# A decoder layer on one core: the minimum inside ELU made by ScalarE as Relu of the negated sum

**Profile.** One profiled execution on the slowest core, in us unless ns is written; L12 is line 12 of the kernel. 1 busy time (PEld: TensorE's weight loads), 2 busy tenths in 40 slices (PEclk: granted clock), 3 DMA queues, 4 the chain that ended last, 5 costly groups with the idle time before them and its releaser, 6 DMA issues.

```text
span 1410.9 us, 23940 instructions
## 1 busy us (share of the span) xinstructions
PE 1209.4 (86%) x7630; PEld 888.3 (63%) x7630; DVE 982.7 (70%) x4037; ACT 704.3 (50%) x1308; POOL 642.1 (46%) x658
## 2 busy tenths in 40 slices
PE   6989979977999999999999999998999988755554
PEld 3564655764676678567766776677677765643443
DVE  6653324449768986898689769976997686477454
ACT  2232125424456775676468647764776486533000
POOL 1000000000255754665366546564657465777776
PEclk9999999999999999999999999999999999977777
DMA  9013010000265654665466546564646465766765
GB/s 352 2 44 139 1 49 0 1 19 1 62 182 150 179 193 132 177 188 152 132 179 181 154 131 186 151 175 133 178 139 197 129 181 147 205 194 192 204 201 168
DMA packets 68289, 196.89 MB, mean 140 GB/s; under 512 B 12273, under 2 KB 23889, under 8 KB 67538
## 3 DMA queue, kind: packets, MB, share of 16 engines
q0 software_dynamic: 51536, 169.06, 41.7%
q1 hardware_dynamic: 15362, 22.23, 4.5%
q10 hardware_dynamic: 1280, 4.20, 1.2%
HBM read 189.15 MB, written 2.10 MB: 136 GB/s over the span
## 4 chain that ended last, share of the span: by engine, by line
PE 51%; DVE 25%; ACT 10%; issue 5%; DMA 4%; POOL 3%; DVEq 2%; POOLq 0%; ACTq 0%
PE ps L1568 17%; PE ps L1870 9%; PE ps L1597 7%; PE ps L1830 6%; DVE nmx L1091 5%; DVE region L931 5%; DMA region<-in_table,experts 3%; ACT T L489 3%; PE ps L1591 3%; POOL region L308 3%; PE ps L1852 3%; DVE T L1133 2%; ACT T L495 2%; DVE topi L1141 2%; PE ps L1902 2%
## 5 line engine op out<-in xcount | busy, mean ns | idle before, releaser
L308 POOL DMA_INDIRECT region<-in_table,experts x640 | 635.3, 993 | 672.2 <-issue 425.9
L1870 PE MATMUL ps<-region 128*128 128x256 f32 x1260 | 317.8, 405 | 75.1 <-DVE region L952 44.8
L1870 PEld LDWEIGHTS ps<-region 128*128 128x128 f32 x1260 | 248.4, 203 | 152.4 <-ACT region L452 51.8
L931 DVE CUSTOM_DVE_ANT_0 region<-region,xc 128x256 f32<-128x256 f32 x640 | 235.4, 422 | 64.9 <-DMA region<-in_table,experts 61.6
L1091 DVE TENSOR_REDUCE nmx<-ps 128x1 f32<-128x1024 f32 x128 | 156.5, 1223 | 99.9 <-PE ps L1830 96.6
L495 ACT ACTIVATE T<-ps 128x1024 f32<-128x1024 f32 x128 | 130.2, 1017 | 127.4 <-PE ps L1597 127.3
L1597 PE MATMUL ps<-ident,T 128*128 128x128 f32 x1088 | 149.1, 282 | 39.3 <-ACT T L489 36.7
L452 ACT ACTIVATE region<-ident,hdot 128x128 f32<-128x128 f32 x560 | 173.3, 389 | 15.8 <-DVE hdot L941 14.5
L489 ACT ACTIVATE T<-ps,nmx 128x1024 f32<-128x1024 f32 x128 | 142.5, 1113 | 75.5 <-DVE nmx L1091 74.5
L1597 PEld LDWEIGHTS ps<-ident,T 128*128 128x128 f32 x1088 | 120.1, 143 | 94.6 <-ACT T L489 56.5
L1830 PE MATMUL ps<-kT,T 64*128 64x512 f32 x256 | 145.4, 648 | 17.9 <-ACT T L489 10.4
(11 more groups left out here) (203 smaller groups left out, 1602.1 us busy)
## 6 DMA issues: line engine op xcount, KB each, us to landing
region<-in_table,experts POOLq DMA_INDIRECT x640, 3.7
qT_swap<-T ACTq DMA_DIRECT2D x16, 256.0 KB, 3.7
w2ox<-in_ctx SPq DMA_DIRECT2D x1, 2048.0 KB, 14.1
region<-in_Wff SPq DMA_DIRECT2D x1, 2048.0 KB, 7.9
vecs<-in_vecs POOLq DMA_DIRECT2D x1, 1152.0 KB, 8.0
T<-in_x SPq DMA_DIRECT2D x1, 1024.0 KB, 5.6
region<-in_WkT SPq DMA_DIRECT2D x1, 1024.0 KB, 8.3
T<-in_Wk SPq DMA_DIRECT2D x1, 1024.0 KB, 10.3
```

Source lines behind the costliest of these rows:

```text
L308: pool.indirect_dma_start(rows[:, slot, :], None, a["table"], bass.IndirectOffsetOnAxis(experts[:, g * TOPK + i:g * TOPK + i + 1], 0)).the ...
L931: ins = dve.tensor_tensor_reduce(rows[:, slot, 0:D], rows[:, slot, 0:D], xc[:], 1.0, 0.0, ALU.mult, ALU.add, hdot[:, j:j + 1])
L1870: pe.matmul(expert_sum, rows[:, slot, 0:P], rows[:, slot, D:2 * D], start=False, stop=(j == NE - 1), skip_group_check=True).then_inc(rows_ ...
```

**Timings so far.**

- time, median of 3 runs (lowest to highest): 1413.94 us (1412.51 to 1418.18)
- the profiled execution: time, span: 1412.68 us, 1410.9 us
- granted TensorE clock, mean: 0.961 of full
- busy: TensorE, its weight loads: 1209.4 us (86%), 888.3 us (63%)
- busy: VectorE, ScalarE, GpSimd: 982.7 us (70%), 704.3 us (50%), 642.1 us (46%)
- chain that ended last, by engine: TensorE 51%, VectorE 25%, ScalarE 10%, issue 5%, DMA 4%, GpSimd 3%
- the bias sum (L1025), x8: 1222 ns each
- the minimum (L1027), x8: 1228 ns each
- ELU's exponential (L393), x8; table loads charged to its line, x5: 1008 ns; 1283 ns
- `elu_join` (L1032), x8: 1225 ns each

**Computes.**

```python
out1 = _layernorm(x + attn_out, ln1_g, ln1_b)
h = jax.nn.elu(out1 @ W1 + b1)          # 1024 rows x 1024
ffn_out = h @ W2 + b2
return _layernorm(out1 + ffn_out, ln2_g, ln2_b)
...
# x = p for p > 0, exp(p) - 1 otherwise; the kernel makes it as
# max(exp(min(p, 0)) - 1, p)
```

**Change tried.** ScalarE makes r = Relu(-p) from the sum p in SBUF into the PSUM bank, and then exp(-r), with a semaphore of its own between the two. As -Relu(-p) = min(p, 0), the result is the same. VectorE's `elu_parts` keeps the bias sum alone and signals it directly; `elu_join` is as before.

```diff
-        f1_ps, elu_in, elu_exp, f1_sb, f2_ps = (sem(n) for n in ("f1_ps", "elu_in", "elu_exp", "f1_sb", "f2_ps"))
+        f1_ps, elu_in, elu_neg, elu_exp, f1_sb, f2_ps = (
+            sem(n) for n in ("f1_ps", "elu_in", "elu_neg", "elu_exp", "f1_sb", "f2_ps"))
...
             def elu_exponential(t):
                 if real(t):
                     act.wait_ge(elu_in, t + 1)
-                    act.activation(ps[:, 3, :], ps[:, 3, :], ACT.Exp).then_inc(elu_exp, 1)
+                    act.activation(ps[:, 3, :], pre_a, ACT.Relu, scale=-1.0).then_inc(elu_neg, 1)
+                    act.wait_ge(elu_neg, t + 1)
+                    act.activation(ps[:, 3, :], ps[:, 3, :], ACT.Exp, scale=-1.0).then_inc(elu_exp, 1)
...
             def elu_parts(t):
                 if real(t):
                     dve.wait_ge(f1_ps, t + 1)
-                    link(dve.tensor_tensor(pre_a.rearrange("p (f n) -> p f n", f=FC),
-                                           ps[:, 3, :].rearrange("p (f n) -> p f n", f=FC), spread(b1c[:], P), ALU.add))
-                    dve.tensor_scalar(ps[:, 3, :], pre_a, 0.0, None, ALU.min).then_inc(elu_in, 1)
+                    dve.tensor_tensor(pre_a.rearrange("p (f n) -> p f n", f=FC),
+                                      ps[:, 3, :].rearrange("p (f n) -> p f n", f=FC), spread(b1c[:], P),
+                                      ALU.add).then_inc(elu_in, 1)
```

**Predicted.** The bound was taken as a chain through VectorE, ScalarE and TensorE's product with W2. 5 x 1.0 - 3 x 0.2 gave 4.4 us slower, taken as 3.5 us for slack and gathers: 1417.5 us, range 1411 to 1423.

**Outcome.** About level: a run takes 0.29% more time than it did.

The changed kernel took 1417.24 us (median of 20 runs, 1413.79 to 1422.03), the kernel before 1412.78 us beside it (20 runs, 1409.92 to 1418.35). The ratio is 1.0029, with a 95% interval of 1.0017 to 1.0041: slower by about 4.1 us. The profiled execution of the changed kernel has a span of 1413.7 us, the one of before 1410.9 us.

What follows compares the result with a forecast made beforehand.

Steps and rivals of the forecast that it cites:

- The load stands directly ahead of the exponential, behind functions that need no table: On ScalarE after the GELU: the table load falls between Relu and Exp, in the chain, ending at 1075.05.
- The join starts 1.0 us later in the tiles with a load: VectorE's join in five tiles: starts at 1076.10 in place of 1075.09, 1.0 us later in each.
- The saved VectorE pass is lost in idling: VectorE after its head maximum: stands idle until the join, so the 1.23 us removed per tile is lost.
- TensorE waits for the join 6 times, 3.8 us in all: Ahead of the product with W2, kernel before: these waits put the join's end on the path or within a few tenths.
- slack that the prediction had left unsized: Ahead of the product with W2: some tiles have slack, part of the step from 4.4 us to 3.5 us.
- 0.2 us earlier in the three tiles without a load, -0.6 us: VectorE's join in three tiles: starts 0.2 us earlier in each, entered as - 3 x 0.2.
- Waits for gathered rows absorb some: At the waits for gathered rows: part of the delay is absorbed, with slack taking 4.4 us to 3.5 us.
- The stronger way to slower: The late join also pushes later heads and row gathers: about 1.8 us lost each turn, kernel 1423 us.
- The rival to the other side: On ScalarE: the load goes ahead of Relu, where it is hidden; kernel 1412 us, chance 2 in 10.

Runs made afterwards that it cites:

- two loads in the chain: The changed kernel with a one-column ScalarE Sqrt, which needs its own table, between Relu and Exp in five tiles: 1433.87 us, ratio 1.0121 to the kernel before.

**Why the prediction was right, and which of its steps were off.**

The main cause of the measured outcome: the automatic table load for the exponential, 1.28 us, had been hidden beside VectorE's passes, and Relu pulled it behind the wait for VectorE's sum, into the chain, in five of the eight tiles. In the changed kernel the load begins 2.30 us after the start of the sum in place of 0.34 us. With the load alone moved back ahead of Relu, by an exponential of one column ahead of the wait, the kernel took 1414.80 us, ratio 1.000 (0.9983 to 1.0018) to the kernel before, against 1.0029 (1.0017 to 1.0041) for the change. With the load alone made late in the kernel before, by a copy of one column behind the wait, it took 1422.43 us, ratio 1.0049 (1.0028 to 1.0070).

Point by point:

- **The load stands directly ahead of the exponential, behind functions that need no table: right.** It was read off a ScalarE copy in the kernel before that ran after a GELU without a load. Relu behaved the same in all five tiles. The Trainium skill, page "ScalarE: Activation LUTs", section "Table sets: the hidden batching unit", says that cheap functions such as relu and copy are in every set; this trace agrees, as Relu ran after the GELU with no load before it. The same page, section "What ACT_TABLE_LOAD costs", gives a load 1.28 us and a drain of some 1.38 us on top. The 1.28 us are what these traces show; the drain is not seen between these instructions, since Relu ended at 1074.64, the load ran from 1074.66 to 1075.94 and the exponential began at 1075.95. Here the measurement decides: about 1.3 us in all.
- **The join starts 1.0 us later in the tiles with a load: right.** Measured 4.63 us in place of 3.60 us from sum to join, 1.03 us, the same in all five.
- **The saved VectorE pass is lost in idling: right.** VectorE had 9.8 us less to do, and waited for the exponential 16.4 us in place of 2.1 us. With Relu left out altogether the kernel took 1410.40 us, ratio 0.9971: the spared pass gains when nothing takes its place in the chain.
- **TensorE waits for the join 6 times, 3.8 us in all: misread.** The row in the profile of the kernel before adds the weight load's waits (2.3 us, 3 times) to the matmul's (1.6 us, 3 times) of the same three products. So the join was on the path in three tiles only (2, 6 and 7), and in tiles 3, 4 and 5 the product started 0.40, 0.62 and 0.44 us after the join was done, against 0.05 us in tiles 6 and 7. That is the slack that the prediction had left unsized; the cost there was 0.69, 0.46 and 0.65 us, against 1.03 us in tiles 6 and 7, together 3.9 us of the predicted 5 x 1.0.
- **0.2 us earlier in the three tiles without a load, -0.6 us: mis-sized.** It came to -0.2 us. Tile 2 gained 0.25 us. In tile 0 the join started 0.24 us earlier, from 3.60 to 3.36 us after the sum, but the product did not (6.24 us in both). In tile 1 ScalarE was still busy when the sum was ready, and the product started 0.07 us later.
- **Waits for gathered rows absorb some: open.** The delays at the product add up to 3.7 us, and the ratio is worth 4.1 us, with 2.4 to 5.8 us as its bounds, so by the times nothing need be absorbed. The profiled executions hint at a little. From tile 3's sum to tile 7's the changed kernel took 547.7 us against 545.8 us, 1.9 us more, although its products for tiles 3 to 6 had started 2.8 us later in all; and between the sums of tiles 5 and 6 VectorE waited 0.8 us for gathered rows in place of 2.1 us. Behind tile 7's sum it was 2.0 us longer, of which that tile's product explains 1.0 us. This is one execution of each, so no size can be given.

The prediction's 3.5 us was 5.0 us for the late joins, less 0.6 us for the early ones, less 0.9 us for slack and gathers together. The starts of the product show 5.2, less 0.2, less 1.3 us of slack, or 3.7 us. The mechanism was right, but that the sum is so close is in part luck, as the errors of its terms nearly cancel.

The stronger way to slower that was named, 1.8 us in each turn through later heads and gathers, did not occur: that would be 9 us in five turns, the ratio is worth 5.8 us at most, and the product started 1.03 us later at most in a tile. The rival to the other side, a load that goes ahead of Relu and is hidden, did not occur by itself either. Its price of 1412 us was also too low, as the load ends 1.62 us after the sum's start and the sum is ready after 1.22 us: made to go ahead by the one-column exponential, it gave a join 3.83 us after the sum's start, later than the 3.60 us of the kernel before, and 1414.80 us.

**What to carry to other kernels.**

When work moves to ScalarE, look at which table stands before and after it: an operation that needs no table, put between a GELU and an exponential, moves the automatic load behind whatever that operation waits for. A load that stands ahead of the wait is hidden as far as the wait lasts, and an exponential of one column (0.20 us) in front of the wait keeps it there. What outlasts the wait still counts: with Relu left out the load ended 0.41 us after the sum, and VectorE stood idle 0.35 us ahead of the join. And taking a pass off one engine was worth nothing here, as the engine then waited for the one that took it over: sum up the chain between the two, with the loads in it, not the busy times.

**What the runs showed that was not expected.**

- A longer idle stretch of TensorE cost twice. With two loads in the chain, TensorE stood idle 1.8 to 2.8 us ahead of the product, and in three of five tiles the product itself then ran at a mean granted clock of 0.53 to 0.70 and took 5.41 or 6.78 us in place of 3.72 us. Idle time alone does not say when: with 1.89 us of it ahead of tile 3's product the clock stayed at 1.00, and with 1.90 us ahead of tile 5's it fell. In the changed kernel itself the wait in tile 7 was 1.39 us and the clock stayed at 1.00; so it did from tile 3's sum to tile 7's product in the profiled executions of the kernel before, of the one with the load ahead of Relu and of the one without Relu, where no idle stretch ahead of these products was above 0.6 us. The Trainium skill, page "TensorE: Matmul & The Clock Gate", section "What's actually happening", gives two levels, 1.2 and 2.4 GHz. This trace agrees: tile 5's product, at 0.70 in the mean, has 0.50 from 812.90 to 816.10 us and 1.00 from 816.30 to 817.80 us, so 0.53 and 0.70 are means over both levels.
- The scatter between executions goes with the clock. Of the 27 runs of the kernel before beside the experiments, the 16 with a mean granted clock of 0.962 or more took 1412.8 us on average, and the 11 with 0.961 or less took 1418.1 us. That is more than the effect studied. Of the changed kernel's 20 runs, 9 had 0.962 or more and took 1415.5 us on average, and 11 had 0.961 or less and took 1419.6 us. That is 2.7 and 1.5 us above the same groups of the kernel before, which were taken on another occasion. So the change is slower in both groups, but how much of the 4.1 us is delay and how much the mix of the two groups is not settled, nor whether the change makes the lower group more frequent. In the profiled execution with the load ahead of Relu (clock 0.958, span 1417.8 us) most of the extra time, 5.2 of 6.9 us, lies ahead of the first ELU with a load: tile 3's sum starts at 530.83 us in place of 525.65 us, and from there to tile 7's sum it takes 546.0 us, against 545.8 us before and 547.7 us in the changed kernel. So a single profile's span says little here, and the distance between two points of it says more.
